# Burst of score products, expert weights in pieces, one scatter a tile, and a new opening

### What is the reference?

```python
# x: [4, 512, 128]; 16 heads of 8, window 32; 8 latent heads, 64 latents; 8 experts, 2 for each token
Q, K, V = x @ wq, x @ wk, x @ wv
local = softmax(mask(Qb @ Kw^T / sqrt(8))) @ Vw          # blocks of 32 queries, 64 keys
GQ = x @ wgq; GK = pool8(x @ wgk); GV = pool8(x @ wgv)   # mean over chunks of 8 tokens
rem = softmax(causal(GQ @ GK^T / sqrt(8))) @ GV @ r_out_w
att = (sigmoid(Q.gate_l) * local + sigmoid(Q.gate_r) * rem) @ w_out
x = layernorm(x + att)
h = int(x[:, 0] + x[:, 1]) mod 8                          # experts h and h + 1
moe = sum over the two experts e: 0.5 * (relu(x @ W1[e] + b1[e]) @ W2[e] + b2[e])
out = layernorm(x + moe)
```

### What does the change do?

It has seven parts. (1) In each tile all 16 row-score products are issued first, then the 16 mask products. (2) The expert weights come as 16 transfers, two a tile from tile 4 to tile 11, instead of two; loads of x for batches 2 and 3 and of b2 are also tied to tiles. (3) GpSimd issues one scatter a tile for batches 0 and 1; batch 2's four follow the last layernorm. (4) The rank products R move from behind weighing at k = 0 to behind the remote part at k = 1, and batch 2's to t = 16. (5) At the start, 14 transposes run before the first projections, and GQ and G of batch 0 come before V. (6) GpSimd expands GKx first, in two slices each with its own signal, then GVx. (7) Tile 0's latent scores are issued before its row scores.

```diff
@@ order of TensorE's small uses
         def behind_remote(t):
             b, k = divmod(t, KT_)
-            return [("G", b + 1)] if k == 2 and b + 1 < NB else []
+            u = [("G", b + 1)] if k == 2 and b + 1 < NB else []
+            if (k == 1 and 2 <= b < NB) or t == T:
+                u.append(("R", b - 2))
+            return u
         def behind_weighing(t):
...
-            if k == 0 and 2 <= b <= NB:
-                u.append(("R", b - 2))
@@ SyncE
-            for b in range(2, NB):
-                load_x(b)
...
-            sp.dma_start(w1_s[:], W1.rearrange("e p f -> p e f")).then_inc(f_in, 16)
-            sp.dma_start(w2_s[:], W2.rearrange("e (c p) d -> p e c d", p=P)).then_inc(f_in, 16)
+            for t in range(T):
+                sp.wait_ge(exped[1], t + 1)
+                if t < NB - 2:
+                    load_x(t + 2)
+                if t == NB - 2:
+                    sp.dma_start(b2r[:].rearrange("p e d -> p (e d)"),
+                                 b2.rearrange("e d -> (e d)").partition_broadcast(P)).then_inc(b2_in, 16)
+                if t >= T - E - 4:
+                    e = t - (T - E - 4)
+                    if e < E:
+                        sp.dma_start(w1_s[:, e, :], W1[e]).then_inc(f_in, 16)
+                        sp.dma_start(w2_s[:, e, :, :], W2[e].rearrange("(c p) d -> p c d", p=P)).then_inc(f_in, 16)
@@ GpSimd, expand_gk
-                link(nc.gpsimd.tensor_tensor(GVx[...], ...))
-                nc.gpsimd.tensor_tensor(GKx[0:LD, q, :, :, :], ...).then_inc(gk_done, 1)
+                for m in (slice(0, 1), slice(1, KT_)):
+                    nc.gpsimd.tensor_tensor(GKx[0:LD, q, m, :, :], ...).then_inc(gk_done, 1)
+                nc.gpsimd.tensor_tensor(GVx[...], ...).then_inc(gv_done, 1)
@@ GpSimd, loop over t
-                if t == 1:
+                if t == KT_:
                     pool.wait_ge(b2_in, 16)
...
-                if k == 1 and 2 <= b <= NB:
-                    scatter(b - 2)
+                if 2 * KT_ + 2 <= t < T + 2:
+                    c, i = divmod(t - 2 * KT_ - 2, KT_)
+                    scatter(c, chunks[c][i:i + 1])
+                if t == T + 2:
+                    scatter(NB - 2, chunks[NB - 2])
@@ VectorE
-                if k == 0 and 2 <= b <= NB:
-                    mark_group(b - 2)
-                if k == 1 and 2 <= b <= NB:
+                if (k == 0 and 2 <= b < NB) or t == T - 1:
+                    mark_group(b - 2 if t < T - 1 else NB - 2)
+                if (k == 1 and 2 <= b < NB) or t == T:
                     place(b - 2)
@@ TensorE, score_rows
                 for i in range(BLK):
                     o = k * P + i * W
+                    for g in range(BLK):
+                        j, z = divmod(g, 2)
+                        opens = j == 1 or (z == 1 and k < 2)
+                        mm(bS[j][i * W:(i + 1) * W, z * 768:z * 768 + 256],
+                           QT[g * W:(g + 1) * W, q, o:o + W], Kx[g * W:(g + 1) * W, q, :, o:o + 2 * W],
+                           start=opens, stop=False, skip_group_check=True)
+                for i in range(BLK):
                     neg = neg4[:, 1 if k == 0 and i == 0 else 0, :]
                     for g in range(BLK):
                         j, z = divmod(g, 2)
-                        out = bS[j][i * W:(i + 1) * W, z * 768:z * 768 + 256]
-                        opens = t == 0 or j == 1 or (z == 1 and k < 2)
-                        mm(out, QT[...], Kx[...], start=opens, stop=False, skip_group_check=True)
-                        last = mm(out, ident4[g * W:(g + 1) * W, :],
+                        last = mm(bS[j][i * W:(i + 1) * W, z * 768:z * 768 + 256], ident4[g * W:(g + 1) * W, :],
                                   neg[g * W:(g + 1) * W, :]..., start=False, stop=False, skip_group_check=True)
@@ TensorE, the order at the start and in tile 0
             pe.wait_ge(ident_ok, 1)
+            for _ in range(14):
+                nc.tensor.transpose(bL[:, 0:P], ident[:], ident[:])
             pe.wait_ge(vconst_ok, 1)
-            for use in first_uses:
+            for use in first_uses + early_uses:
                 fill(use)
             for t in range(T + 3):
                 if 1 <= t <= T:
                     turn(t - 1, 0)
-                if 1 <= t < T:
+                if t == 0:
+                    pe.wait_ge(wv_in, 16)
+                    fill(("V", 0))
+                if t < T:
                     score_latent(t)
...
-                if t == 0:
-                    pe.wait_ge(wv_in, 16)
-                    fill(("V", 0))
                 if t < T:
                     score_rows(t)
-                if t == 0:
-                    for use in early_uses:
-                        fill(use)
-                    score_latent(0)
```

More of the change, by code:

```diff
@@ L175, in bass_windowed_latent_attention_hash_moe @@
         gk_done = sem("gk_done")
+        gv_done = sem("gv_done")
         xp_done = sem("xp_done")
@@ L262, in bass_windowed_latent_attention_hash_moe @@
         pj = {}
-        for use in (first_uses + [("V", 0)] + early_uses + others(0)
+        for use in (first_uses + early_uses + [("V", 0)] + others(0)
                     + [u for t in range(1, T + 3) for u in [("V", t)] * (t < T) + others(t)] + [("R", NB)]):
@@ L424, in expand_gk @@
                 q = b % 2
-                link(nc.gpsimd.tensor_tensor(
+                for m in (slice(0, 1), slice(1, KT_)):
+                    n = m.stop - m.start
+                    nc.gpsimd.tensor_tensor(
+                        GKx[0:LD, q, m, :, :],
+                        GKs[0:LD, q, m.start * LB:m.stop * LB].rearrange("p (m l) -> p m l", l=LB).unsqueeze(2).to_broadcast(
+                            [LD, n, LH, LB]),
+                        blk16[0:LD, 0:LH].unsqueeze(1).unsqueeze(3).to_broadcast([LD, n, LH, LB]),
+                        ALU.mult).then_inc(gk_done, 1)
+                nc.gpsimd.tensor_tensor(
                     GVx[:, q, :, :, 0:2 * HD],
@@ L428, in expand_gk @@
                     headmask[:].rearrange("p (a c) -> p a c", a=LP).unsqueeze(1).to_broadcast([P, KT_, LP, 2 * HD]),
[L429 to L434, removed]
+                    ALU.mult).then_inc(gv_done, 1)
             def layernorm(t):
@@ L446, in layernorm, with scatter @@
                                         ALU.subtract, ALU.mult).then_inc(ln_done, 1)
-            def scatter(c):
+            def scatter(c, rows):
                 pool.wait_ge(placed, c + 1)
@@ L452, in scatter @@
                     pool.wait_ge(padded, 16)
-                for t in chunks[c]:
+                for t in rows:
                     pool.wait_ge(ln_done, t + 1)
@@ L477, in _ @@
                     nc.gpsimd.tensor_tensor(b2s[:, E - 1, :], b2r[:, E - 1, :], b2r[:, 0, :], ALU.add).then_inc(b2_ok, 1)
-                if k == 1 and 2 <= b <= NB:
-                    scatter(b - 2)
-            scatter(NB - 1)
-            scatter(NB)
+                if 2 * KT_ + 2 <= t < T + 2:
[3 more added lines that the diff above has]
+                    scatter(NB - 2, chunks[NB - 2])
+            scatter(NB - 1, chunks[NB - 1])
+            scatter(NB, chunks[NB])
             ahead(pool, idx_ok, rs1, rs2, by=RING)
@@ L546, in take @@
                     if n >= 1:
-                        act.wait_ge(gk_done, n)
+                        act.wait_ge(gk_done, 2 * n)
+                        act.wait_ge(gv_done, n)
                     nc.scalar.mul(GKs[:, q, :], src[:, 0:NL], 1.0 / CH)
@@ L595, in _ @@
                     take(("V", t))
-                    for use in early_uses if t == 0 else []:
-                        take(use)
                 if 2 <= t < T + 2:
@@ L982, in score_rows @@
                         j, z = divmod(g, 2)
-                        out = bS[j][i * W:(i + 1) * W, z * 768:z * 768 + 256]
-                        opens = t == 0 or j == 1 or (z == 1 and k < 2)
-                        mm(out, QT[g * W:(g + 1) * W, q, o:o + W], Kx[g * W:(g + 1) * W, q, :, o:o + 2 * W],
-                           start=opens, stop=False, skip_group_check=True)
-                        last = mm(out, ident4[g * W:(g + 1) * W, :],
+                        last = mm(bS[j][i * W:(i + 1) * W, z * 768:z * 768 + 256], ident4[g * W:(g + 1) * W, :],
                                   neg[g * W:(g + 1) * W, :].unsqueeze(1).to_broadcast([W, 4, 2 * W]),
@@ L994, in score_latent @@
                 b, k = divmod(t, KT_)
+                if k < 2:
+                    pe.wait_ge(gk_done, 2 * b + k + 1)
                 if k == 0:
-                    pe.wait_ge(gk_done, b + 1)
                     if b < 2:
@@ L1005, in score_latent @@
                               GKx[:, b % 2, m:m + n, :, :].rearrange("p m h l -> p (m h l)"),
-                              start=(t > 0), stop=False, skip_group_check=True)
+                              start=True, stop=False, skip_group_check=True)
                 last.then_inc(scores[2], 1)
@@ L1054, in weigh @@
```

(4 more changed lines are left out.)

### What does the profiler show before the change?

The page is one execution under the profiler, slowest core; times in us unless marked ns, Lnnn a source line. Parts: engine busy times, 40 slices in busy tenths (PEclk is TensorE's granted clock), DMA queues, the critical chain, the costliest instruction groups (busy, mean ns, idle before and its releaser), DMA issues.

```text
span 270.0 us, 10075 instructions
## 1 busy us (share of the span) xinstructions
PE 224.1 (83%) x3645; PEld 190.7 (71%) x3645; DVE 148.0 (55%) x509; ACT 115.5 (43%) x328; POOL 119.7 (44%) x214
## 2 busy tenths in 40 slices
PE   2949998999999899997999720089999999999940
PEld 1435676886888668885787510089999999999940
DVE  7502531676558675585656666126556555656540
ACT  3214652666546665463556300024443444433420
POOL 6142502334243348533372276224555555555561
PEclk9995997999999999997999955579999999999996
DMA  3409990000000001000010000111222112211100
GB/s 99 117 2 165 359 257 5 5 5 2 2 2 2 5 4 43 2 5 2 2 42 4 2 29 29 40 24 49 59 49 59 49 43 55 51 42 41 44 19 6
DMA packets 14597, 12.31 MB, mean 46 GB/s; under 512 B 2415, under 2 KB 11859, under 8 KB 14560
## 3 DMA queue, kind: packets, MB, share of 16 engines
q1 hardware_dynamic: 12992, 9.55, 13.6%
q0 software_dynamic: 1280, 2.11, 2.3%
q10 hardware_dynamic: 288, 0.13, 0.2%
HBM read 9.15 MB, written 3.16 MB: 46 GB/s over the span
## 4 chain that ended last, share of the span: by engine, by line
PE 61%; DMA 12%; DVE 8%; issue 7%; POOL 4%; ACT 2%; DVEq 2%; POOLq 1%; ACTq 0%
DMA out<-yo,idx 11%; PE bS L985 7%; PE bT L1036 7%; PE bS L1135 4%; PE bS L1004 4%; PE bV L1051 4%; PE bV L1144 4%; PE bV L1151 3%; PE bJ L959 3%; PE bS L1018 2%; PE bS L1139 2%; PE bL L1084 2%; PE bV L1056 2%; PE bT L1139 2%; DVEq L273 2%
## 5 line engine op out<-in xcount | busy, mean ns | idle before, releaser
L623 ACT ACTIVATE ha<-bS,b1c 128x128 f32<-128x128 f32 x88 | 25.2, 368 | 55.2 <-PE bS L1135 55.2
L578 ACT COPY PTs<-bT 128x512 f32<-128x512 f32 (+3 forms) x48 | 25.7, 536 | 26.6 <-PE bT L1036 26.6
L488 POOL DMA_INDIRECT out<-yo,idx x22 | 24.4, 1111 | 20.2 <-POOL idx L504 15.4
L439 POOL TENSOR_SCALAR rstd<-mv 128x1 f32<-128x1 f32 x16 | 3.8, 238 | 55.8 <-DVE mv L740 55.7
L701 DVE TENSOR_REDUCE mx<-bS 128x8 bf16<-128x128 f32 (+3 forms) x16 | 7.8, 490 | 37.7 <-issue 24.7
L1036 PE MATMUL bT<-ident,Pr 128*128 128x128 f32 x168 | 28.0, 286 | 0.1
L1135 PE MATMUL bS<-xsT,w_s 128*128 128x128 f32 x176 | 24.7, 285 | 0.7 <-DVE xsT L856 0.7
L985 PE MATMUL bS<-Kx,QT 32*32 32x256 f32 x512 | 24.3, 406 | 0.0
L1036 PEld LDWEIGHTS bT<-ident,Pr 128*128 128x128 f32 x168 | 20.7, 149 | 4.4 <-issue 4.1
L1151 PE MATMUL bV<-w_s,hb 128*128 128x128 f32 x176 | 23.3, 275 | 0.0
L1144 PE MATMUL bV<-w_s,ha 128*128 128x128 f32 x176 | 23.3, 275 | 0.0
(11 more groups left out here) (188 smaller groups left out, 493.4 us busy)
## 6 DMA issues: line engine op xcount, KB each, us to landing
w_s<-in_L_ffn_W SPq DMA_DIRECT2D x1, 2048.0 KB, 13.9
xs<-groups SPq DMA_DIRECT2D x23, 64.5 KB
xk<-groups SPq DMA_DIRECT2D x22, 64.5 KB
x_tok<-in_L_attn_x SPq DMA_DIRECT2D x4, 256.0 KB, 3.3
groups<-padrows SPq DMA_DIRECT2D x1, 516.0 KB, 6.2
b2r<-in_L_ffn_b SPq DMA_DIRECT2D x1, 512.0 KB, 7.8
out<-yo,idx POOLq DMA_INDIRECT x22, 2.4
groups<-x,pos POOLq DMA_INDIRECT x16, 2.4
```

The lines of the kernel that those rows point to most:

```text
L488: nc.gpsimd.indirect_dma_start(out.rearrange("b s d -> (b s) d"), bass.IndirectOffsetOnAxis(ap=idx[:], axis=0), rows, None, bounds_check=T ...
L578: nc.scalar.copy(PTs[:, j, 0:m, :], bT[:, 0:m * P].rearrange("p (c q) -> p c q", c=m)).then_inc(turned_out, 1)
L623: nc.scalar.activation(ha[:, c, :], bA[:, c * P:(c + 1) * P], ACT.Relu, bias=b1c[:, e * FC + c:e * FC + c + 1]).then_inc(relu_a, 1)
```

### How fast was the old version?

| what | before |
|---|---|
| median of 3 runs | 273.71 us (273.6 to 274.11) |
| profiled execution, own time | 271.74 us |
| its span | 270.0 us |
| granted TensorE clock, mean of the span | 0.921 |
| busy TensorE / VectorE / ScalarE / GpSimd | 224.1 / 148.0 / 115.5 / 119.7 us |
| fp32 score products (L985) | 24.3 us busy, 512 records |
| expert weights and b2 on the DMA queues | 20 to 40 us |
| chain of waits, shares | TensorE 61%, DMA 12%, VectorE 8%, issue 7%, GpSimd 4% |

### What happened to the run time?

Faster: a run takes 7.4% less time than it did.

The kernel takes 254.03 us (median of 10 runs, 251.24 to 255.39) against 273.75 us; the ratio is 0.9258, with an interval of 0.9221 to 0.9295. The ratio compares fast executions alone, so it says a little more than the two medians. By it the kernel is 20.3 us faster (1 - 0.9258, times 273.75), where 9 were forecast. The profiled execution of the new kernel, 258.45 us with a span of 256.7 us, is slower than all its timed ones: TensorE's clock fell to half at 133.7 us, while the last tiles still ran, and stayed there into the first tiles of the experts. Stretches before 130 us are read from it; what is read behind that carries the lower clock.

The account below looks back on a forecast made before the run. TensorE was taken to bound the attention stage, with only idle time to win there. The terms 3 + 2 + 3 + 1 + 0.5 - 0.5 gave 9 us, so 273.7 became 264.7 us, range 260.5 to 269.5.

Parts of the forecast that it names:

- The weights: Middle of the G products under full DMA: TensorE stops 1.74 us, clock low after; 16 pieces bring back 3 us.
- The burst: Row scores of each tile: products before masks keep the same 48 passes; 0 to 1 us gained, taken as 0.5.
- The opening: Start of the kernel: first maximum about 3 us earlier; fewer pauses and warming transposes return about 2 us.
- Scatters and the end: Tiles 9 and 13: TensorE's gaps shrink by 1 us; end of attention: last issue no earlier, 0.5 us lost.
- The rival for the other side: Row-score burst loses overlap, 0.7 us a tile, and weight pieces stall tiles 4 to 11: 275 us; slower 0.06.

### Why was the prediction wrong: the terms for the weights and for the burst were too small?

The forecast was a gain of 9 us, 264.7 us in the range of 260.5 to 269.5; the kernel took 254.0 us and gained 20.3. Two main causes were shown by undoing them one at a time: the expert weights in pieces (11.1 us lost with whole weights put back) and the burst (8.1 us lost with the masks put back between the products). The forecast had 3 and 0.5 for them.

**The weights.** The step was: TensorE stops 1.74 us amid full DMA, the clock is low behind it, so pieces bring back 3 us. The place and the mechanism were right, and for the old kernel so was the size: there the pieces take 3.3 us out of the way from tile 2's to tile 3's row scores (12.4 against 9.1 us), and 6.7 us out of the whole. The error was to carry the old kernel's stop over into the new one. The stop has no fixed length. It begins when TensorE comes to a certain place in its instructions, after 465 product records in all three kernels that have it, and ends 1.35 to 1.6 us after a late packet of instructions has landed. A faster kernel comes there sooner and waits longer: 1.74 us in the kernel before, 3.11 us with the burst added, 4.61 us in the new kernel with whole weights, and behind the longest stop the clock was at 0.67 in 40 to 50 us. With whole weights the new kernel needs 17.3 us from tile 2's to tile 3's row scores, with pieces 8.6.

Tile 3's row scores began at 46.4, 47.2 and 45.4 us in the three kernels with whole weights, although tile 1's had begun at 26.2, 24.2 and 20.7 us, and at 38.0 us in the new kernel. So most of what the opening and the burst gain ahead of that place is lost at it while the weights are whole, and the pieces are worth 6.7 us alone and 11.1 us together with the rest. By the ratios, all that is new besides burst and pieces (opening, ranks, scatters) gained 2.6 us while the weights were whole (0.9761 against 0.9665) and 5.6 us once they came in pieces (0.9756 against 0.9553); 5.5 had been forecast for it. The intervals of these two overlap, those of 6.7 and 11.1 do not (5.2 to 8.2 and 9.4 to 12.9). The sum added terms that are not independent.

**The burst.** The step was: the same 48 passes a tile, thus 0 to 1 us in all, 0.5. Counting passes was the error, since their order has a price. In the old order, with fp32 score products and bf16 masks in turn, the 48 records of a tile take 1.49 us; with all score products first they take 0.96 us, in every tile from tile 1 on. 0.53 us times 16 tiles is 8.5; the burst gained 6.5 us alone in the kernel before and 8.1 in the new kernel. With a mask four products behind its own the two kinds change places 23 times a tile instead of 31, and the stretch was 1.36 us; an equal price of 17.7 ns for each change gives 1.35. No row of the old trace says that the stretch could be shorter; that took a run.

The Trainium skill, page "TensorEngine Tiling (Array Packing)", section "Key Properties" under "Tiling Modes", says that different tiles of the array load and multiply in parallel, and the list of configurations ahead of it has 16 tiles in the 32x32 mode. The trace agrees in kind. On the full array a record of 256 columns takes 0.22 us in fp32 and 0.11 us in bf16 at full clock (0.87 us for four, 0.44 us for four, in the new kernel's chain of waits). One after another the 32 and 16 records of a tile would thus take an estimated 8.7 us; in 1.49 us some six run at a time, in 0.96 us some nine, and nothing like 16 was seen.

**The opening.** The step was 3 us for the earlier maximum and 2 us for the clock. The maximum came 19.81 - 16.43 = 3.4 us earlier. How much of the clock came back differs from trace to trace: in 20 to 27 us it was 0.92 in the new kernel's instead of 0.59, with the next batch's K products still at 2.03 us, but it was 1.00 in those of two variants with the same opening, where these products took 1.12 us; with whole weights, also behind that opening, it was 0.55 in 14 to 20 us. With the old opening put back the new kernel was 7.4 us slower (4.9 to 9.9), where 5 had been forecast; the traces show 2.8 us of it by tile 3, and up to 3.7 us at tile 1. The term was about right or somewhat small. What the 14 transposes give by themselves was not tried.

**Scatters and the end.** The step was 1 us from tiles 9 and 13 and 0.5 us lost at the end. This part was not undone by a run. By the traces, tile 8's to the last tile's row scores take 55.4 us with the old scatters and 54.1 us with the new ones (the kernel before with pieces, and the new kernel without the burst, which have the same score stretch): 1.3 us, near the forecast. From the last tile's row scores to the first expert product it was 35.3 to 35.4 us in three kernels with the old order and 34.5 to 34.9 us in three with the new one. So in these the end gained 0.5 to 0.9 us and did not lose 0.5; two other traces of the new order, in which the clock fell earlier, have 36.7 and 36.9 us, so this stays unsettled.

**The rival for the other side** was that the burst would lose overlap and the pieces would stall the instruction stream. Neither happened: in the new kernel, 40 to 50 us has TensorE busy for all 10 us, and in tiles 4 to 11, where the pieces land, the longest time in its chain of waits that is put down to no cause is 0.56 us. The stream was stalled by the whole weights; what stops of this kind are left in the new kernel take 0.56 and 0.83 us.

### What carries over to other kernels?

A stop that ends with an outside event, here the arrival of instructions behind full transfers, is not worth its length in the trace: work out when it ends, and when the engine would get there once the other parts of the change are in. Gains ahead of it are lost at it, and removing it is worth its own length, the low clock behind it and those gains. To find out whether a stop belongs to the program or to the stream of instructions, count the engine's records up to it in several variants. Where small products of two kinds alternate on small tiles of the array, group them by kind, even when their number stays the same, and judge it by the start of the operation behind them.

### What did the runs show of the hardware?

TensorE stopped between products that had nothing left to wait for while the DMA engines were full, mostly with 4 MB of weights: 1.74 us in the kernel before, 1.14 and 3.11 us with the burst added, 4.61 us in the new kernel with whole weights. The three long stops came after the same number of product records, 465, and every one of the four ended 1.35 to 1.6 us after a packet of 16 KB on the queue of instructions. With the same bytes in 16 pieces the stop is not gone altogether but short: the new kernel has two with the same sign, of 0.56 us at 84.2 us and of 0.83 us at 120.6 us, which ended 1.36 and 1.55 us after such a packet. Ahead of the second the DMA engines were nearly idle, so full transfers make such stops long but are not needed for one.

A long stop had a second price, the clock. The granted clock of the span in 40 slices, in tenths, of the kernel before, and of the new kernel without the burst:

```profile
PEclk9995997999999999997999955579999999999996
```

```profile
PEclk9999999999999999999999755589999999999995
```

The first falls in slice 4, behind the pauses of the opening, again in slice 7, behind the stop in tile 2, and in slice 19; the second only at the end of attention, where TensorE has little to do in every variant. Behind the stop of 1.14 us the clock did not fall. The Trainium skill, page "TensorE: Matmul & The Clock Gate", section "What's actually happening", states that the clock takes one of two levels and that activity releases it; the traces agree, with 1.0 and 0.5 granted.

The same page of the Trainium skill, section "Wait — 56ns, not 53.3ns?", says that matmuls never start less than about 25 ns apart. The trace does not contradict it: an fp32 product leaves two records, so the 48 records in 0.96 us are 32 products, one each 30 ns on average.
